# First GIN layer of a graph network: steps reordered, and gathered rows summed by two fp32r matmuls on high and low parts

## The edit

The first layer's pipeline gets four buffers for the loads (K = 4) in place of two, loads and gathers are issued five steps ahead, and the loop is unrolled over four steps. VectorE does the small operations of the statistics once for a pair of tiles, and takes statistics two tiles earlier. The scale of a gathered row moves from the one-hot tile to the row itself. A gathered row is then split in a high part (ScalarE) and a low part (VectorE), and each window's one-hot matmul becomes two fp32r matmuls. The hidden layer is first written out whole by ScalarE, which adds the bias b1a there, and is split from that copy, the high part of its second half by VectorE; the bias matmuls into psA are left out, and the four bias matmuls of 256 columns into psB become two of 512. On TensorE the sums of tile s+1 now come before the first product of tile s.

```diff
-for _name, _n in (("b1b", DH), ("b1a", DH)):
+for _name, _n in (("b1b", DH), ("b1b_again", DH)):
...
+                    (c["b1a"][:, 0:1], given["b1a"][0:P].rearrange("(p o) -> p o", o=1)),
...
+        K = 4
+        xg = sb("xg", [P, K, TW, D])
...
+        gc_hi, gc_lo = sb("gc_hi", [P, 2, W, D], F32R), sb("gc_lo", [P, 2, W, D], F32R)
-        hot = sb("hot", [P, 2, W, T, WP[0]])
+        hot = sb("hot", [P, 2, W, T, WP[0]], F32R)
...
             @block.vector
             def _(dve):
+                nc.vector.tensor_scalar(half[:, :], c["flag"][:, 0:1], 0.5, None, ALU.mult).then_inc(flag_split, 1)
+                nc.vector.tensor_scalar(floor[:, :], c["flag"][:, 0:1], c["eps"][:, :], c["flag"][:, 1:2],
+                                        ALU.mult, ALU.add).then_inc(flag_split, 1)
+
                 def step(s, p):
...
+                    r2, r4, pair, ahead = (p + 2) % K, p, (p // 2 + 1) % 2, (p + 3) % K // 2
+                    p, q = p % 2, (p + 1) % 2
                     if live(s + 2):
                         n = s + 2
...
+                        if live(s):
+                            dve.wait_ge(t_done, s + 1)
+                        if p == 0:
+                            dve.wait_ge(small_done, n * 10 + 20)
+                        for w in range(W):
+                            ins = nc.vector.tensor_scalar(gc[:, p, w, :], xg[:, r2, T + w, :],
+                                                          mean[:, pair, p, T + w:T + w + 1],
+                                                          rstd[:, pair, p, T + w:T + w + 1], ALU.subtract, ALU.mult)
+                        ins.then_inc(gath_normed, 1)
+                        for w in range(W):
+                            nc.vector.tensor_scalar(hot[:, p, w, :, 0:WP[w]], c["iota"][:, :, 0:WP[w]],
+                                                    c["key"][:, ds(n * W + w, 1)], None, ALU.is_equal)
+                    if live(s + 4):
+                        dve.wait_ge(own_loaded[r4], count_of(s + 4, r4, K))
+                        dve.wait_ge(gath_loaded[r4], count_of(s + 4, r4, K) * W)
                         for t in range(TW):
...
+                            nc.vector.bn_stats(st[:, p, t, :], xg[:, r4, t, :]).then_inc(small_done, 1)
+                    if p == 1 and live(s + 3):
+                        n = s + 3
+                        dve.wait_ge(small_done, n * 10 + 14)
+                        nc.vector.tensor_tensor(mdif[:, :, :], st[:, :, :, 1], st[:, :, :, 4], ALU.subtract).then_inc(small_done, 1)
+                        nc.vector.tensor_tensor(vsum[:, :, :], st[:, :, :, 2], st[:, :, :, 5], ALU.add).then_inc(small_done, 1)
+                        nc.vector.tensor_tensor(msum[:, :, :], st[:, :, :, 1], st[:, :, :, 4], ALU.add).then_inc(small_done, 1)
...
+                        dve.wait_ge(small_done, n * 10 + 18)
+                        nc.vector.scalar_tensor_tensor(out=var[:, :, :], in0=vsum[:, :, :], scalar=1.0 / D, in1=msq[:, :, :],
+                                                       op0=ALU.mult, op1=ALU.add).then_inc(var_ready, 2)
+                        if isinstance(s, int) and s == -3:
+                            dve.wait_ge(flag_split, 2)
+                        nc.vector.tensor_scalar(mean[:, ahead, :, :], msum[:, :, :], half[:, 0:1], None,
+                                                ALU.mult).then_inc(small_done, 1)
                     if live(s + 1):
                         dve.wait_ge(t_hi, s + 2)
                         nc.vector.tensor_tensor(ht_lo[:, q, :], psT[q][:, :], f32(ht_hi[:, q, :]), ALU.subtract).then_inc(t_lo, 1)
                     if live(s + 2):
...
+                        dve.wait_ge(gath_hi, s + 3)
+                        nc.vector.scalar_tensor_tensor(out=gc_lo[:, p, :, :], in0=gc[:, p, :, :], scalar=0.0,
+                                                       in1=f32(gc_hi[:, p, :, :]), op0=ALU.max,
+                                                       op1=ALU.subtract).then_inc(gath_ready, 1)
+                    if live(s):
+                        dve.wait_ge(a_hi[0], s + 1)
+                        nc.vector.tensor_tensor(at_lo[:, p, 0, :], act_f[:, p, 0, :], f32(at_hi[:, p, 0, :]),
+                                                ALU.subtract).then_inc(a_lo, 1)
+                        dve.wait_ge(a_full, s * 2 + 2)
+                        if live(s - 2):
+                            dve.wait_ge(b_done, (s - 1) * 2)
+                        nc.vector.tensor_copy(at_hi[:, p, 1, :], act_f[:, p, 1, :]).then_inc(a_hi[1], 1)
+                        dve.wait_ge(a_hi[1], s + 1)
+                        nc.vector.tensor_tensor(at_lo[:, p, 1, :], act_f[:, p, 1, :], f32(at_hi[:, p, 1, :]),
+                                                ALU.subtract).then_inc(a_lo, 1)
+                    if p == 1 and live(s + 3):
+                        dve.wait_ge(dev_ready, n + 2)
+                        if live(s - 1):
+                            dve.wait_ge(own_normed, s + 1)
+                        nc.vector.reciprocal(rstd[:, ahead, :, :], dev[:, :, :]).then_inc(small_done, 1)
+                        dve.wait_ge(small_done, n * 10 + 20)
+                        nc.vector.scalar_tensor_tensor(out=nmr[:, ahead, :, :], in0=mean[:, ahead, :, :], scalar=-1.0,
+                                                       in1=rstd[:, ahead, :, :], op0=ALU.mult, op1=ALU.mult
+                                                       ).then_inc(rstd_ready, 2)
+                run_pipeline(dve, sh, step, -4, S, K)
 
             @block.scalar
             def _(act):
                 def step(s, p):
...
+                    r2, pair, p, q = (p + 2) % K, (p // 2 + 1) % 2, p % 2, (p + 1) % 2
+                    if live(s + 1):
+                        act.wait_ge(t_done, s + 2)
+                        nc.scalar.activation(ht_hi[:, q, :], psT[q][:, :], ACT.Copy).then_inc(t_hi, 1)
+                    if live(s + 2):
+                        act.wait_ge(rstd_ready, s + 3)
+                        act.wait_ge(own_loaded[r2], count_of(s + 2, r2, K))
+                        if live(s):
+                            act.wait_ge(t_done, s + 1)
+                        for t in range(T):
+                            ins = nc.scalar.activation(xn[:, p, t, :], xg[:, r2, t, :], ACT.Relu,
+                                                       bias=nmr[:, pair, p, t:t + 1], scale=rstd[:, pair, p, t:t + 1])
+                        ins.then_inc(own_normed, 1)
+                        act.wait_ge(gath_normed, s + 3)
+                        nc.scalar.activation(gc_hi[:, p, :, :], gc[:, p, :, :], ACT.Relu).then_inc(gath_hi, 1)
                     if live(s):
                         for m in range(2):
                             act.wait_ge(a_done, s * 2 + (m + 1))
                             if live(s - 2) and m == 0:
                                 act.wait_ge(b_done, (s - 1) * 2)
...
+                            nc.scalar.activation(act_f[:, p, m, :], psA[m][:, :], ACT.Relu,
+                                                 bias=c["b1a"][:, m:m + 1]).then_inc(a_full, 1)
+                        act.wait_ge(a_full, s * 2 + 1)
+                        nc.scalar.activation(at_hi[:, p, 0, :], act_f[:, p, 0, :], ACT.Copy).then_inc(a_hi[0], 1)
+                    if p == 1 and live(s + 3):
+                        if isinstance(s, int) and s == -3:
+                            act.wait_ge(flag_split, 2)
+                        act.wait_ge(var_ready, s + 5)
+                        nc.scalar.activation(dev[:, :, :], var[:, :, :], ACT.Sqrt, bias=floor[:, :],
+                                             scale=c["flag"][:, 0:1]).then_inc(dev_ready, 2)
                     if live(s - 1):
                         if live(s - 3):
                             act.wait_ge(stored[q], count_of(s - 3, q))
...
                             act.wait_ge(b_done, s * 2 - (1 - half))
                             nc.scalar.activation(flat(hout[:, q, 2 * half:2 * half + 2, :]), psB[half][:, :],
                                                  ACT.Relu).then_inc(b_read, 1)
...
+                run_pipeline(act, sh, step, -3, S, K)
 
             @block.tensor
             def _(pe):
                 def step(s, p):
                     q = 1 - p
-                    if live(s):
-                        pe.wait_ge(t_lo, s + 1)
-                        for m in range(2):
-                            if live(s - 1):
-                                pe.wait_ge(a_lo, (s - 1) * 2 + (m + 1))
-                            nc.tensor.matmul(psA[m][:, :], bias_parts(c, "b1a", m * P, (m + 1) * P), c["ones3"][:, :],
-                                             start=True, stop=False)
-                            product(nc, psA[m][:, :], *weight(c, "w1a", 0, m * P, (m + 1) * P), ht_hi[:, p, :],
-                                    ht_lo[:, p, :], False, True).then_inc(a_done, 1)
                     if live(s + 1):
```

(106 more changed lines are left out.)

17 lines of the change are left out of this document (2 added, 15 removed).

## What the kernel has to compute

```python
def _gin_conv(x, edge_index, Wa, ba, Wb, bb):
    src, dst = (edge_index[0], edge_index[1])
    agg = jax.ops.segment_sum(x[src], dst, num_segments=x.shape[0])
    h = x + agg
    h = jnp.maximum(h @ Wa + ba, 0.0)
    return h @ Wb + bb

h = jnp.maximum(_layernorm(x, axis=-1), 0.0)
# first layer (128 -> 256 -> 256), then its relu:
h = jnp.maximum(_gin_conv(h, edge_index, W1a, b1a, W1b, b1b), 0.0)
out = _gin_conv(h, edge_index, W2a, b2a, W2b, b2b)
x = x + out      # then two GCN layers on the same edges
```

## Where the time went without the edit

| | before |
|---|---|
| measured time, median of 3 (lowest to highest) | 4061.25 us (4056.85 to 4061.9) |
| the profiled execution's own time | 4068.08 us |
| its span in the trace | 4066.3 us |
| busy share of the span: TensorE matmul, VectorE, ScalarE, GpSimd | 93%, 82%, 65%, 56% |
| granted TensorE clock, mean | 0.992 |
| first layer, 400 to 800 us: ScalarE busy | 266.89 us |
| 400 to 1200 us: wait of ScalarE's normalising (L1090) for VectorE's scale (L1053) | 230.4 us, 122 times |
| 400 to 1200 us: wait of VectorE's statistics (L1021) for the loads | 37.3 us, 63 times |
| VectorE: seven-column operations of the statistics (L1023 to L1032, L1045, L1066), mean of one | 164 to 191 ns |
| VectorE: split of a 512-column bank (L1036, L1041), mean of one | 681 and 680 ns |
| VectorE: one-hot tile with a second scalar (L1061, 176 columns); without (second layer, L1236) | 368 ns; 307 ns |
| TensorE: bias (L1111) and three products of 512 columns into psA, from one L1111 to the next | 803.91 to 804.84 us |

### Profiler output for the unedited kernel

One profiled execution on the slowest core, in us unless ns is written; L12 is line 12 of the kernel. 1 busy time (PEld: TensorE's weight loads), 2 busy tenths in 40 slices (PEclk: granted clock), 3 DMA queues, 4 the chain that ended last, 5 costly groups with the idle time before them and its releaser, 6 DMA issues. The chain is left out here.

```text
span 4066.3 us, 103217 instructions
## 1 busy us (share of the span) xinstructions
PE 3778.2 (93%) x24956; PEld 3257.4 (80%) x24956; DVE 3336.3 (82%) x11458; ACT 2629.6 (65%) x5989; POOL 2271.3 (56%) x2607
## 2 busy tenths in 40 slices
PE   2799999999999899999999999997989897888888
PEld 2688888888888788888888888886777776777777
DVE  6899999999999788888888888885656665877877
ACT  0566666666666589999999999995555553222222
POOL 4444444444444354555555454544777776777776
PEclk9999999999999999999999999998999999999999
DMA  1344444444444477777877777775777776999998
GB/s 30 120 149 150 148 152 151 149 151 149 154 148 152 139 229 251 248 251 250 252 249 251 248 250 250 250 244 173 218 219 218 219 218 218 296 288 286 292 291 269
DMA packets 392051, 851.05 MB, mean 209 GB/s; under 512 B 70527, under 2 KB 71940, under 8 KB 391970
## 3 DMA queue, kind: packets, MB, share of 16 engines
q1 hardware_dynamic: 310664, 667.95, 47.0%
q0 software_dynamic: 79360, 181.48, 19.3%
q10 hardware_dynamic: 1978, 1.06, 0.1%
HBM read 542.09 MB, written 308.51 MB: 209 GB/s over the span
## 5 line engine op out<-in xcount | busy, mean ns | idle before, releaser
L1463 POOL DMA_INDIRECT c_gat<-g_rows,c_ix x980 | 959.1, 979 | 368.8 <-issue 265.4
L1222 POOL DMA_INDIRECT b_gat<-h,b_ix x588 | 633.8, 1078 | 272.7 <-POOL b_ix L1219 150.3
L1485 DVE SCALAR_TENSOR_TENSOR c_v<-c_psZ,rsdeg,bg_sb 128x128 f32<-128x128 f32 x1568 | 441.5, 344 | 375.3 <-PE c_psZ L1548 369.0
L1007 POOL DMA_INDIRECT a_xg<-in_x_dram,a_ix x588 | 560.8, 954 | 278.4 <-POOL a_ix L1004 153.3
L1512 ACT ACTIVATE c_sums<-c_psT 128x512 f32<-128x512 f32 x392 | 234.3, 598 | 652.3 <-PE c_psT L1540 649.6
L1540 PE MATMUL c_psT<-c_hot,c_gat 128*128 128x364 f32 (+5 forms) x2352 | 611.4, 394 | 0.0
L1090 ACT ACTIVATE a_xn<-a_xg,a_nmr,a_rstd 128x128 f32<-128x128 f32 x784 | 323.6, 483 | 363.3 <-DVE a_rstd L1053 363.3
L1540 PEld LDWEIGHTS c_psT<-c_hot,c_gat 128*128 128x128 f32 x2352 | 415.9, 191 | 132.0 <-issue 74.9
L47 PE MATMUL a_psB<-w_hi,a_at_lo 128*128 128x256 f32 x1568 | 505.7, 323 | 0.0
L49 PE MATMUL a_psB<-w_hi,a_at_hi 128*128 128x256 f32 x1568 | 441.4, 281 | 0.0
L48 PE MATMUL a_psB<-w_lo,a_at_hi 128*128 128x256 f32 x1568 | 441.0, 281 | 0.0
(11 more groups left out here) (178 smaller groups left out, 9996.3 us busy)
## 6 DMA issues: line engine op xcount, KB each, us to landing
h<-a_hout SPq DMA_DIRECT2D x196, 512.0 KB, 3.1
b_own<-h SPq DMA_DIRECT2D x196, 512.0 KB
c_own<-g_rows SPq DMA_DIRECT2D x392, 256.0 KB, 3.4
x<-b_xs SPq DMA_DIRECT2D x196, 256.0 KB, 2.0
g_rows<-b_hn SPq DMA_DIRECT2D x196, 256.0 KB, 3.5
g_rows<-c_res SPq DMA_DIRECT2D x196, 256.0 KB
c_xs<-x SPq DMA_DIRECT2D x196, 256.0 KB
a_xg<-in_x_dram SPq DMA_DIRECT2D x195, 256.0 KB, 3.6
```

What stands on the lines that cost most here:

```text
L1007: pool.indirect_dma_start(xg[:, q, T + w, :], None, x, bass.IndirectOffsetOnAxis(ap=ix[:, q, w:w + 1], axis=0)).then_inc(gath_loaded[q], 16)
L1222: pool.indirect_dma_start(gat[:, r, w, :], None, h1, bass.IndirectOffsetOnAxis(ap=ix[:, r, w:w + 1], axis=0)).then_inc(gath_loaded[r], 16)
L1463: pool.indirect_dma_start(gat[:, p // 2, k, :], None, g, bass.IndirectOffsetOnAxis(ap=ix[:, here, w:w + 1], axis=0)).then_inc(gath_loaded[ ...
L1485: ins = nc.vector.scalar_tensor_tensor(out=v[:, p, t, :], in0=psZ[p][:, t * D:(t + 1) * D], scalar=c["rsdeg"][:, ds(s * T + t, 1)], in1=bi ...
```

## Expected

VectorE was taken to set the first layer's step: 5.7 to 6.0 us of work plus a little waiting, 6.1 us, 0.42 us less. Over 196 steps that is 82 us, giving 3980 us, between 3925 and 4050.

## On the chip

The edit hardly moved the run time (-0.27%).

The changed kernel takes 4047.99 us (median of 8 runs, 4043.26 to 4052.04) against 4058.63 us before (median of 8, 4054.06 to 4062.38). The ratio is 0.9973, with a 95% interval of 0.9964 to 0.9983: faster by 0.27%, or 10.6 us, where 81 us were forecast (4061.25 to 3980). The profiled execution took 4050.55 us, its span 4048.7 us. The profiled execution of the kernel before lay some 9 us above its median, so the two profiles differ by 17.6 us (4066.3 to 4048.7) and not by 10.6 us.

A forecast was written before the change was run, and what follows sets the result against it.

The forecast's parts named there:

- the tiny operations: VectorE, first layer: two flag operations and a dummy copy go, eight small operations serve two tiles, about 1.4 us less.
- VectorE would set the step: First layer: VectorE's work, with a little waiting, bounds the step at 6.1 us, 0.42 us less.
- VectorE's queue would shrink by 0.3 to 0.5 us: First layer: VectorE's savings less its added work net to 0.3 to 0.5 us less a step by durations.
- less by spacing: VectorE's net saving is smaller counted by spacing than by durations, leaving some 5.7 to 6.0 us a step.
- the saving of a scalar in the one-hot tiles: VectorE, first layer: the one-hots save 3 x 0.06 us a step.
- The added low part: VectorE, first layer: the low part of the gathered rows adds about 0.5 us, half of 949 ns at 768 columns.
- The copy: VectorE, first layer: an added 512-column copy costs at most 0.68 us a step.
- The waiting around the work: First layer: a little waiting on top of VectorE's some 5.7 to 6.0 us makes a step of 6.1 us.
- The earlier loads: First layer: issuing loads earlier removes VectorE's waits for them.
- TensorE's total: First layer: about 0.6 us a step less from sums and psA bias matmuls, leaving some 5.8 to 5.9 us.
- The forecast's two readings of the sums: TensorE window sums: 0.87 us as plain fp32, 0.71 us as six fp32r matmuls of the same width in the second layer.
- The strongest opposing case: New handovers between VectorE and ScalarE stall the in-order engines: step 6.8 us, 4116 us; chance of slower 0.09.

## Review

### Why the prediction was wrong in size, and right in direction

The forecast was 3980 us, between 3925 and 4050; the measured 4048 us lies inside the range, 2 us from its slow end, but the gain was 10.6 us where about 80 were forecast. The forecast step was 6.1 us and the measured one 6.36 us.

**The main cause.** VectorE's queue sets the step of the changed kernel, and the change did not make that queue shorter. By starts in the timeline, pairing the tiny operations and dropping some freed 0.88 us a step and the one-hot tiles 0.19 us; the low part of the gathered rows took 0.47 us, their second scalar 0.19 us and a copy of the hidden layer's half 0.45 us. The sum is +0.04 us, and VectorE's busy time went from 6.07 to 6.08 us a step. The numbers that show it: with nothing left out, and one 512-column copy (0.45 us) moved from VectorE to ScalarE, the changed kernel took 3958.21 us in place of 4048, and its step fell from 6.36 to 5.90 us. With the split of the gathered rows alone undone, which takes their handover to ScalarE along with VectorE's low part, it took 3969.49 us and its step fell to 5.97 us.

**That VectorE would set the step held.** With the statistics taken over half the columns, 0.46 us less for VectorE and every handover in place, the step fell by 0.30 us, to 6.06 us; VectorE then waited 0.13 us a step for ScalarE's high part, and TensorE was busy for 5.90 us of it.

**The step that failed: VectorE's queue would shrink by 0.3 to 0.5 us.** It shrank by nothing: 6.07 us busy a step before, 6.08 after. The sum has two terms that were too good. First, the tiny operations were taken at their durations of 0.17 to 0.30 us, 1.4 us in all, though a tiny operation with nothing to wait for starts 0.08 to 0.10 us after the one before; they were worth 0.88 us. The 6.07 us from which they were taken counts overlapping time once, so whole durations could not be taken from it. The forecast said "less by spacing" and went from the 5.57 to 5.77 us of its own sum to 5.7 to 6.0 us, by an allowance that no row sized. Second, the saving of a scalar in the one-hot tiles was counted (0.19 us, as forecast), and the same scalar's arrival in the gathered rows was put at nothing: three of them went from 0.58 to 0.77 us. With that scale left out, the changed kernel took 4022.13 us and its step 6.22 us. The added low part was sized well (0.47 us against 0.5). The copy took 0.45 us where the sum had 0.68 as its bound; by luck this hid a third of the two misses.

The Trainium skill, Vector Engine (DVE) Microarchitecture Reference, section "Measured stream behaviour on trn2", gives a built-in VectorE operation 1.04 ns a column and about 75 ns per instruction once the queue overlaps. The trace agrees with that rule at 7 and 14 columns (0.08 to 0.10 us start to start, 0.08 to 0.09 by the rule), at 384 (0.47 and 0.47) and for subtractions of 512 (0.60 and 0.61); the gathered rows with two scalars, at 0.26 us for 128 columns, lie above its 0.21 us, with one scalar, at 0.19 us, just below it, and the copy of 512 columns, at 0.45 us, well below its 0.61 us.

**The waiting around the work.** 0.1 us was forecast on top of some 6.0 us. The measured step of 6.36 us is VectorE's 6.08 us busy and 0.28 us of short gaps: 0.11 us a step where the loop turns (0.43 us at each turn, which is every fourth step), and the rest in pieces, most of them ahead of operations that need the result of the one before.

**Where the 31 us that the layer did gain in the profiled executions came from.** The earlier loads took away VectorE's wait of 0.3 us a step, as forecast. Alone on the kernel before they gave 7.0 us (4054.18 against 4061.15 us), since TensorE at 6.44 us a step held next; the relief of TensorE by two bias matmuls alone gave nothing (4064.13 us, ratio 1.0005), since the wait for the loads held next. The kernel before stood on two limits, and relief of either left the other holding it. The two together without the rest of the change were not run.

**TensorE's total came out nearly as forecast, and was worth little.** Its busy time fell from 6.51 to 5.93 us a step, forecast at 5.8 to 5.9. The sums in fp32r save 0.16 us, as forecast: from the first transpose of a tile to the second product behind the sums it is 1.38 us, and 1.54 us with plain fp32 sums in the changed kernel. Most of the rest is the bias matmuls: with plain sums and TensorE busy all the time, the step was 6.44 us in the kernel before with early loads and 5.97 us in the changed kernel. The forecast's two readings of the sums, 0.87 and 0.71 us, end at different groups; that they differ by the right 0.16 us is luck in part. With VectorE's queue as the limit the saving is worth nothing: 0.16 us of TensorE was bought with 0.47 us of VectorE for the low part, and the step is 0.39 us longer with the split than without it.

**The strongest opposing case did not occur.** It had the new handovers from VectorE to ScalarE and back stall the engines up to a step of 6.8 us. In the changed kernel VectorE waited in them less than 0.1 us a step. They show once VectorE has less to do: 0.13 us a step with half the statistics.

**Outside the layer's 195 steps** no loss was forecast, and 13.4 us were lost in the profiled executions. The fill was 4.5 us longer (1.4 us with the split undone). Of the other 8.9 us, 7.1 us are in the second layer, which took 1336.1 us in place of 1329.0 from its first to its last transpose on TensorE; the cause of both losses stays open.

### What to carry to other kernels

When two engines stand next to each other at the limit, add up the queue of each by the distance from start to start in its timeline, operand by operand, and not by the durations of its instructions, which overlap. Where instructions are pipelined, take their neighbours along: fp32r and plain fp32 sums differ by 0.05 us from their start to the next group's, and by 0.16 us together with the groups beside them. Splitting operands to make a matmul cheaper pays only if the engine that makes the parts has room: here 0.16 us of matmul time cost VectorE 0.47 us. Before giving an engine more work, look for one with room: one copy moved from VectorE to ScalarE made the changed kernel some 90 us faster.

### What the runs showed of the hardware that was not expected

- A VectorE operation with a second scalar read per partition took 0.06 us longer: 0.19 us for three in the gathered rows (0.58 to 0.77 us, and 0.59 us again with a constant in its place), and 0.19 us for three one-hot tiles (0.84 us, and 0.65 us when it left them). The arithmetic of the gathered rows and the output type of the one-hot tiles changed along with it and were not tried alone.
- VectorE's copy of 512 fp32 columns to fp32r took 0.45 us to the next start, though the next operation needs its result; a subtraction of the same width took 0.60 us.
- Six fp32r matmuls in place of three plain fp32 sums shorten the groups beside them too: of 0.16 us, 0.05 us lie between the starts of the sums and of what follows, and the rest in the transposes ahead and the product behind.
- The second layer, whose code is the same, took 1334.9 to 1336.1 us from its first to its last transpose in the five kernels with the changed first layer, and 1329.0 to 1330.7 us in the three with the old one. TensorE's granted clock was 1.00 in it before and after. What makes these some 6 us was not tried and stays open.
